# A two-layer graph attention kernel: the second layer's linear map centred on chip, sums of squares on ScalarE for the last two units, and new queues for the last unit

## The edit

Without its mean over the outputs, the linear map of layer 1 gives rows of context with mean zero. The kernel now subtracts, in unit 1, each weight row's mean over the outputs, and the bias row's, on chip. With that the context's mean drops out of layer 1's norm: no mean is subtracted, and no `layer_bias` is made. For units 6 and 7 (`squared`) the deviation comes from a sum of squares that ACT makes with `accum_out`, in place of `bn_stats` and `bn_aggr` on DVE. The hi/lo split of layer 1's linear weights moves from unit 0 to unit 1, behind the centring. In the last unit graph 2 now goes DVE (affine), ACT (relu), POOL (residual), and is normalised by DVE as the last one; graph 3 goes wholly through DVE.

```diff
+    def squared(u):
+        return u >= LAST - 1
-        END_ORDER = [0, 1, 2, 3]
-        ACT_ENDS, DVE_ENDS = [0, 1, 2], [3]
+        END_ORDER = [0, 1, 3, 2]
+        ACT_ENDS, DVE_ENDS = [0, 1], [3, 2]
-        POOL_RES, DVE_RES = [0, 1], [2, 3]
+        POOL_RES, DVE_RES = [0, 1, 2], [3]
...
+            def square(u, b):
...
+                src = ctx_bank(b)[:, 0:H] if u == LAST else y[n][:, b, 0:H]
+                nc.scalar.activation(warm[:, 0:H], src, ACT.Square, accum_out=ss[n][:, b:b + 1]).then_inc(ss_done, 1)
...
                 if u == 0:
-                    for kind in range(3):
+                    for kind in range(2):
                         weights_high(1, kind)
+                if u == 1:
+                    weights_high(1, 2)
...
# ACT, end of the last unit
             attention_high(u, 2)
             linear_high(u, 3)
-            output_norm(v, [0])
-            output_norm(v, [1])
-            output_norm(v, [2])
-            output_norm(v, [3])
+            relu_out(1)
             end_norm(0)
+            square(u, 2)
+            square(u, 3)
             end_norm(1)
-            end_norm(2)
+            relu_out(2)
...
+            def centre(c):
+                rows = raw_w[2][:, c, :] if c < HC else b_lin[1]
...
+                nc.vector.bn_stats(centre_stat[:, c, :], rows).then_inc(centre_stats_done, 1)
...
+                nc.vector.bn_aggr(centre_mv[:, c, :], centre_stat[:, c, :]).then_inc(centre_mv_done, 1)
...
+                nc.vector.tensor_scalar(rows, rows, centre_mv[:, c, 0:1], None, ALU.subtract).then_inc(centred, 1)
...
-                    nc.vector.scalar_tensor_tensor(context_of(u, b, slice(0, H)), context_of(u, b, slice(0, H)),
-                                                   mv[n][:, b, 0:1], a_row, ALU.subtract, ALU.mult).then_inc(scale_a_done, 1)
+                    nc.vector.tensor_tensor(context_of(u, b, slice(0, H)), context_of(u, b, slice(0, H)), a_row,
+                                            ALU.mult).then_inc(scale_a_done, 1)
...
# DVE, each group k of unit u
+                    if u == 1 and k <= HC:
+                        centre(k)
+                    if u == 1 and k == NG - 1:
+                        weights_low(1, 2)
...
                 if u == 0:
-                    for kind in range(3):
+                    for kind in range(2):
                         weights_low(1, kind)
...
# DVE, end of the last unit
             linear_low_last(3)
-            layer_stats(u, 2)
+            output_bias(u, 0)
             output_stats(u, 1)
-            layer_moments(u, 2)
-            layer_stats(u, 3)
+            output_moments(u, 1)
+            layer_eps(u, 2)
             scale_a(u, [2])
+            layer_eps(u, 3)
+            scale_a(u, [3])
             layer_den(u, 2)
-            layer_moments(u, 3)
-            output_moments(u, 1)
             layer_scale(u, 2)
-            scale_a(u, [3])
+            output_bias(u, 1)
             affine(u, [2])
-            output_bias(u, 0)
             layer_den(u, 3)
-            add_residual(u, [2])
             layer_scale(u, 3)
-            output_bias(u, 1)
-            output_stats(u, 2)
             affine(u, [3])
-            output_moments(u, 2)
             add_residual(u, [3])
-            output_bias(u, 2)
             output_stats(u, 3)
             output_moments(u, 3)
+            output_stats(u, 2)
+            output_moments(u, 2)
             end_norm(3)
+            end_norm(2)
```

More of the change, by code:

```diff
@@ L51, in gnn_attention_resnorm_kernel @@
     LN_EPS, SUM_EPS, OUT_EPS = 1e-3, 1e-10, 1e-5
-    DDOF = float(np.sqrt(H / (H - 1.0)))
+    DDOF, ROOT = float(np.sqrt(H / (H - 1.0))), float(np.sqrt(1.0 / (H - 1.0)))
     x_q = x_nat.rearrange("(q b) s h -> q s b h", b=QB)
@@ L366, in stats_o_count, with ss_count @@
             return QB * before(u, 1) + (END_ORDER.index(b) if u == LAST else b) + 1
-        def bias_count(u, i):
-            return sum(any(by_gpsimd(v, b) for b in bs) for v in range(u + 1) for m, bs in enumerate(norm_parts(v)) if (v, m) <= (u, i))
+        def ss_count(u, b):
+            return QB * (u - (LAST - 1)) + b + 1
         def out_parts(u):
@@ L690, in weights_high @@
             def weights_high(l, kind):
-                act.wait_ge(w_loaded[l, kind], 16)
+                if (l, kind) == (1, 2):
+                    act.wait_ge(centred, HC)
+                else:
+                    act.wait_ge(w_loaded[l, kind], 16)
                 nc.scalar.activation(w_hi(l, kind), raw_w[kind], ACT.Copy).then_inc(w_hi_done, 1)
@@ L712, in bias_high @@
             def bias_high():
-                act.wait_ge(tab_loaded, 16)
+                act.wait_ge(centred, HC + 1)
                 nc.scalar.activation(bias_hi[:, :], b_lin[1], ACT.Copy).then_inc(bias_hi_done, 1)
@@ L757, in relu_out @@
                 n = LAST % 2
-                act.wait_ge(pool_affine_done, path_count(LAST, b, True))
-                nc.scalar.activation(y[n][:, b, 0:H], y[n][:, b, 0:H], ACT.Relu).then_inc(relu_out_done, 1)
+                if by_gpsimd(LAST, b):
+                    act.wait_ge(pool_affine_done, path_count(LAST, b, True))
+                else:
+                    act.wait_ge(affine_done, path_count(LAST, b, False))
+                src = y[n][:, b, 0:H] if by_gpsimd(LAST, b) else ctx_bank(b)[:, 0:H]
+                nc.scalar.activation(y[n][:, b, 0:H], src, ACT.Relu).then_inc(relu_out_done, 1)
             def normalise(u, b):
@@ L764, in normalise @@
                     act.wait_ge(out_stored, 16 * (before(u - 2, 1) + 1))
-                act.wait_ge(nb_done, bias_count(u, norm_part_of(u, b)))
+                act.wait_ge(k_done, norm_count(u, norm_part_of(u, b)))
                 src = ctx_bank(b)[:, 0:H] if u == LAST else y[n][:, b, 0:H]
-                nc.scalar.activation(y[n][:, b, 0:H], src, ACT.Identity, bias=nb_ln[n][:, b:b + 1],
-                                     scale=k_ln[n][:, b:b + 1]).then_inc(act_z_done, 1)
+                nc.scalar.activation(y[n][:, b, 0:H], src, ACT.Copy, scale=k_ln[n][:, b:b + 1]).then_inc(act_z_done, 1)
+            def square(u, b):
+                n = u % 2
+                if u == LAST:
+                    act.wait_ge(ctx_done, QB * u + b + 1)
+                else:
+                    act.wait_ge(y_done, QB * u + b + 1)
+                if (u, b) != (LAST - 1, 0):
+                    act.wait_ge(ss_done, ss_count(u, b) - 1)
+                src = ctx_bank(b)[:, 0:H] if u == LAST else y[n][:, b, 0:H]
+                nc.scalar.activation(warm[:, 0:H], src, ACT.Square, accum_out=ss[n][:, b:b + 1]).then_inc(ss_done, 1)
             for j in range(W0_BY_ACT):
@@ L809, in _ @@
             sides_high(u, 1)
+            square(v, 0)
             take_context(v, 2)
+            square(v, 1)
             sides_high(u, 2)
             take_context(v, 3)
-            output_norm(v - 1, [1])
+            square(v, 2)
             sides_high(u, 3)
-            output_norm(v - 1, [2])
+            square(v, 3)
             sides_high(u, 4)
-            output_norm(v - 1, [3])
+            normalise(v, 1)
             sides_high(u, 5)
-            normalise(v, 1)
-            linear_high(u, 0)
             normalise(v, 2)
             normalise(v, 3)
+            linear_high(u, 0)
+            output_norm(v - 1, [1])
             exponentials(u, 0)
+            output_norm(v - 1, [2])
             linear_high(u, 1)
@@ L827, in _ @@
             sides_high(u, 7)
+            output_norm(v - 1, [3])
+            square(u, 0)
             sides_high(u, 8)
+            square(u, 1)
+            normalise(u, 0)
             sides_high(u, 9)
-            normalise(u, 0)
             normalise(u, 1)
+            output_norm(v, [0])
+            output_norm(v, [1])
             sides_high(u, 10)
+            linear_high(u, 2)
             sides_high(u, 11)
-            linear_high(u, 2)
             relu_out(0)
+            output_norm(v, [2])
+            output_norm(v, [3])
             exponentials(u, 1)
             exponentials(u, 2)
-            relu_out(1)
             attention_high(u, 1)
@@ L882, in sides_low @@
                                         ALU.subtract).then_inc(g_lo_done, 1)
+            def centre(c):
+                rows = raw_w[2][:, c, :] if c < HC else b_lin[1]
+                if c < HC:
+                    dve.wait_ge(w_loaded[1, 2], 16)
+                else:
+                    dve.wait_ge(tab_loaded, 16)
+                nc.vector.bn_stats(centre_stat[:, c, :], rows).then_inc(centre_stats_done, 1)
+                dve.wait_ge(centre_stats_done, c + 1)
+                nc.vector.bn_aggr(centre_mv[:, c, :], centre_stat[:, c, :]).then_inc(centre_mv_done, 1)
+                dve.wait_ge(centre_mv_done, c + 1)
+                nc.vector.tensor_scalar(rows, rows, centre_mv[:, c, 0:1], None, ALU.subtract).then_inc(centred, 1)
             def linear_sum(u, b):
                 if b == 0 and before(u, layer(u)) == 0:
```

(84 more changed lines are left out.)

12 lines of the change are left out of this document (7 added, 5 removed).

## The program it belongs to

```python
def _layer_norm(z, a, b, eps=0.001):
    mu = jnp.mean(z, axis=-1, keepdims=True)
    sigma = jnp.std(z, axis=-1, keepdims=True, ddof=1)
    return (z - mu) / (sigma + eps) * a + b
h = x
for l in range(2):
    m_left = jnp.einsum('bsh,oh->bso', h, W_left[l])
    m_right = jnp.einsum('bsh,oh->bso', h, W_right[l])
    u_left = jnp.einsum('bih,bjh->bij', h, m_left) / temper
    u_right = jnp.einsum('bih,bjh->bij', h, m_right) / temper
    u = u_left * adj_tri + u_left * diag_mask + u_right * jnp.swapaxes(adj_tri, 1, 2)
    delta_exp_u = jnp.exp(u) * adj
    attention = delta_exp_u / (jnp.sum(delta_exp_u, axis=2, keepdims=True) + 1e-10)
    h_lin = jnp.einsum('bsh,oh->bso', h, W_lin[l]) + b_lin[l]
    ctx = jnp.matmul(attention, h_lin)
    h = jax.nn.relu(_layer_norm(ctx, ln_a[l], ln_b[l]))
out = _layernorm(x + h)          # mean and variance over the last axis, eps 1e-5
```

## The kernel as it stood

| | |
|---|---|
| time, median of 2 runs | 222.59 us (221.41 to 223.77) |
| the profiled execution's own time | 221.57 us |
| its span, slowest core | 219.8 us (cores from 218.7 to 219.8) |
| PE busy | 206.7 us, 94% |
| DVE busy | 162.0 us, 74% |
| ACT busy | 112.3 us, 51% |
| POOL busy | 107.4 us, 49% |
| mean granted clock of TensorE | 0.984 |
| chain that ended last | PE 76%, DVE 14%, issue 3%, DMA 3%, ACT 2% |

### Its profile

How to read it: one execution, slowest core, us unless ns; L and a number is a source line. 1 busy time by engine, 2 the same in 40 slices (tenths; PEclk the granted TensorE clock), 3 DMA queues, 4 the chain that set the end, 5 groups by cost and what they waited for, 6 DMA issues and landing times.

```text
span 219.8 us, 3327 instructions; the slowest of 8 cores (218.7 to 219.8 us)
## 1 busy us (share of the span) xinstructions
PE 206.7 (94%) x1171; PEld 185.0 (84%) x1171; DVE 162.0 (74%) x359; ACT 112.3 (51%) x208; POOL 107.4 (49%) x117
## 2 busy tenths in 40 slices
PE   7799999999999999999999999999999999999920
PEld 2589998899889998899888997899888998999810
DVE  2648887479644886479679954669689986999994
ACT  3549616432649126432569118770578227752761
POOL 2006825562454513362339592274239654397941
PEclk9999999999999999999999999999999999999985
DMA  5999920300224003230223001900220035120033
GB/s 124 272 307 323 303 83 0 98 1 0 63 82 146 1 18 82 57 132 0 66 64 115 0 0 50 230 10 0 56 79 12 0 92 199 74 72 0 0 143 143
DMA packets 11408, 19.22 MB, mean 87 GB/s; under 512 B 1792, under 2 KB 8960, under 8 KB 11392
## 3 DMA queue, kind: packets, MB, share of 16 engines
q1 hardware_dynamic: 11104, 18.82, 28.4%
q10 hardware_dynamic: 288, 0.20, 0.4%
HBM read 12.72 MB, written 3.15 MB: 72 GB/s over the span
## 4 chain that ended last, share of the span: by engine, by line
PE 76%; DVE 14%; issue 3%; DMA 3%; ACT 2%; POOLq 0%; POOL 0%; ACTq 0%; DVEq 0%
PE ps_r L484 17%; PE ps_r L485 17%; PE ps_r L483 17%; PE ps_u L483 4%; PE ps_u L484 4%; PE ps_u L485 4%; DMA z_t<-w_flat 3%; PE ps_c L589 2%; PE ps_c L591 2%; PE ps_c L590 2%; DVE stat_o L1028 2%; DVE y L1020 2%; PE ps_r L530 1%; DVE y L1006 1%; DVE lin L892 1%
## 5 line engine op out<-in xcount | busy, mean ns | idle before, releaser
L1226 POOL TENSOR_TENSOR lin_lo<-lin,lin_hi 128x384 fp32r<-128x384 f32 x30 | 31.9, 1077 | 51.0 <-ACT lin_hi L710 51.0
L484 PE MATMUL ps_r<-h_lo,ws_hi 128*128 128x512 f32 (+1 forms) x144 | 52.4, 364 | 0.0
L485 PE MATMUL ps_r<-h_hi,ws_lo 128*128 128x512 f32 (+1 forms) x144 | 52.3, 363 | 0.0
L483 PE MATMUL ps_r<-h_hi,ws_hi 128*128 128x512 f32 (+1 forms) x144 | 52.3, 363 | 0.0
L881 DVE TENSOR_TENSOR g_lo<-ps_r,g_hi 128x512 fp32r<-128x512 f32 (+1 forms) x52 | 31.9, 624 | 27.4 <-ACT g_hi L700 27.3
L700 ACT ACTIVATE g_hi<-ps_r 128x512 fp32r<-128x512 f32 (+1 forms) x52 | 28.0, 546 | 21.5 <-PE ps_r L485 19.4
L1221 POOL TENSOR_TENSOR h_lo<-h,h_hi 128x512 fp32r<-128x512 f32 x21 | 28.1, 1351 | 18.0 <-ACT h_hi L670 18.0
L710 ACT ACTIVATE lin_hi<-lin 128x384 fp32r<-128x384 f32 x31 | 15.5, 523 | 35.8 <-DVE lin L892 35.8
L483 PE MATMUL ps_r<-wl_hi,h_hi 128*128 128x384 f32 x96 | 32.2, 335 | 0.0
L484 PE MATMUL ps_r<-wl_lo,h_hi 128*128 128x384 f32 x96 | 32.2, 335 | 0.0
L485 PE MATMUL ps_r<-wl_hi,h_lo 128*128 128x384 f32 x96 | 32.1, 335 | 0.0
(11 more groups left out here) (112 smaller groups left out, 376.9 us busy)
## 6 DMA issues: line engine op xcount, KB each, us to landing
h<-z_t SPq DMA_DIRECT2D x64, 48.0 KB, 1.9
h<-x_t SPq DMA_DIRECT2D x3, 768.0 KB, 7.5
x_res<-x_nat SPq DMA_DIRECT2D x3, 768.0 KB, 7.4
out<-y SPq DMA_DIRECT2D x2, 768.0 KB, 4.9
y<-w_lin_t SPq DMA_DIRECT2D x2, 576.0 KB, 8.3
masks<-adj_pair SPq DMA_DIRECT2D x4, 256.0 KB, 3.1
adj_nat<-adj_pair SPq DMA_DIRECT2D x4, 256.0 KB, 4.4
h<-x_t SPq DMA_DIRECT2D x3, 256.0 KB, 6.5
```

The costliest lines, as they stand in the source:

```text
L483: pe.matmul(out_ap, a_hi, b_hi, start=first, stop=False)
L484: pe.matmul(out_ap, a_hi, b_lo, start=False, stop=False)
L485: return pe.matmul(out_ap, a_lo, b_hi, start=False, stop=last)
L1226: nc.gpsimd.tensor_tensor(lin_lo[u % 2][:, b, :], lin32[:, b, :], lin_hi[u % 2][:, b, 0:H].bitcast(fp32), ALU.subtract).then_inc(lin_lo_do ...
```

## Timing with the edit

The kernel now needs 3.4% more time.

Before: 221.98 us, median of 10 runs (221.41 to 223.77). Changed: 229.97 us, median of 11 runs (228.99 to 231.91). The ratio is 1.034, with a 95% interval of 1.030 to 1.038: the change made the kernel slower by 8 us. The cores' spans were 218.7 to 219.8 us before and are 225.4 to 228.1 us now. These runs had a mean granted clock of 0.96 to 0.99. On the chips of the experiments most cores were granted 0.81 from 20 to some 165 us and the full clock around the last unit, so there the kernel before takes 241.2 us, and each experiment is compared with it by a ratio.

The account below looks back on a forecast made before the run. PE was taken to bound the kernel until near 210 us, then a chain through DVE and POOL to 217.49. From 222.59 us, -0.8 at the end and +0.4 in unit 1 gave 222.1 us, range 220.2 to 224.2.

Parts of the forecast that it names:

- the first one: 196 to 204 us: DVE and PE are both full, so DVE work leaving this stretch buys hardly any time.
- The gain at the end: Last unit's end: bn_stats, moments and a residual leave DVE, two squares join ACT; end near 216.7, not 217.49: 0.8 us.
- Unit 1's cost: Unit 1: centrings and weights' low part on DVE delay the attention's low part; PE stalls 0 to 1 us, say 0.4.
- The strongest other side named: Unit 1: DVE's queue runs later than counted, context and linear sums hold PE some 2.5 us, giving 224.3 us.
- 222.59: Whole kernel: the time in us from which the prediction subtracted its net gain of 0.4 us.

Follow-up runs that it names:

- four repairs together: Changed kernel with unit 5's normalisations early, unit 6's two late, POOL's graph 1 deviation before graph 0's ln_a product, DVE's unit 6 bias later: 244.73 us, ratio 1.016.

## Afterwards

### Why the prediction was wrong

The prediction was 222.1 us, within 220.2 to 224.2. The time is 229.97 us against 221.98 us before.

The main cause is the new order of the last unit's queues on ACT, DVE and POOL. Which single places in it cost how much is not split up by the runs. With the order of before put back and the centring and all eight squares kept, the kernel took 240.22 us on a chip where the kernel before took 241.15 us and the changed one 247.44 us. So the new order costs 7.2 us there, and the rest of the change is worth a gain of 0.9 us. That chip granted most cores a clock of 0.81 in the middle of the kernel. At full clock the profiles put 6.4 of 8.3 us behind unit 6's exponential, where the last unit's queues run; the other 1.9 us come last below.

The step that failed is the first one. It held that PE bounds the kernel until the last unit's products end near 210 us and that, as both DVE and PE (7.96 of 8 us) are full in 196 to 204 us, the DVE work that leaves this stretch buys hardly any time. That the removed work buys little fits the gain of 0.9 us. But the step treats the stretch as one where work is only removed. The change also moved other work in it, and the sum put that at nothing without a reason. It measured 3.8 us between the last unit's two exponentials and 1.4 us from there to PE's end, which came at 217.34 us and not at 210.18. PE was full there before because ACT's and DVE's queues fed it in time. In the changed kernel unit 5's output normalisations stand further back, so its store is issued at 200.38 us and not at 190.31; ACT waits 1.87 us for it to land. Through in-order queues this reaches the sides' group 10, the last but one that the last scores need: ACT makes its high part at 209.37 us, some 4 us after PE has finished the group. PE waits 3.48 us. Neither link alone is the cause: with the store early the kernel took 1.023 times the time of before, with unit 6's normalisations behind group 10 it was 1.024, with both of these edits 1.015, beside 1.027 for the changed kernel. With the store early 1.8 of the 3.8 us were left, but 1.7 us were lost up to the last unit's first exponential.

The Trainium skill, PSUM — Partial Sum Buffer, section "Engine vs sequencer instructions", says that the queues of ScalarE, VectorE and GpSimdE are strict FIFO. The trace agrees: POOL made graph 1's deviation at 205.60 us, although its input was ready at 202.1, as it stood behind a product that had waited 3.17 us for ACT.

The clock adds to it, and the prediction had no term for that. Behind PE's wait, in 212 to 214 us, the granted clock is 0.50 (1.2 GHz), and the last linear map's products start every 0.32 us in place of 0.17. The 11 products cost about 1.5 us more; the stretch from the last exponential to PE's end grew by 1.4 us, and by 0.6 to 1.5 us over the eight cores. With the two edits of ACT's queue PE stood for 1.5 us and the clock stayed at 1.00. The length of the pause alone does not decide it: with only the store early PE stood for 1.9 us on all cores, and the clock fell to 0.50 on six and stayed at 1.00 on two; with only unit 6's normalisations late one core stood for 3.02 us and kept its full clock. The Trainium skill, TensorE: Matmul & The Clock Gate, section "What's actually happening", says that the throttled state is the default and activity releases it. The fall to 0.50 behind a pause agrees; the core that kept its clock behind 3.02 us shows that not every pause brings that state back.

The gain at the end, forecast as 0.8 us, came out as a loss of 1.2 us: 8.5 us from PE's end to DVE's end, before 7.3. The forecast let the squares of graphs 2 and 3 start as soon as their context was there, and end some 1.1 us behind PE. In the changed queue they stand behind graph 0's final normalisation. That needs the power that POOL takes of graph 0's variance, which stands behind POOL's residual of graph 1, and this waits for a relu that stands in ACT's queue behind the last linear map's high part. So the square of graph 2 starts at 218.78 us, 1.4 us after PE's last product of all, and the second one ends 2.7 us after it. With the old order, and the squares ahead of all normalisations, they end 0.6 us behind PE and the whole stretch is 6.5 us: the gain of 0.8 us that was forecast exists. From the second square to DVE's end it takes 5.8 us in the changed kernel and 5.9 us with the old order, so the place of the squares lost the gain, and the new route over graph 2 neither won nor lost anything that can be seen.

Unit 1's cost was forecast as 0.4 us of PE waiting for the attention's low part. The linear sum came 1.5 us later and not 3; the weights' low part took 1.36 us and not 2.17. The attention's low part ended at 57.53 us in place of 57.01, in time for PE, whose context product started at 58.85 us. That step overestimated the delay and looked at the wrong consumer. The turned block of layer 0 leaves DVE 0.5 us later, and on the profiled core ACT then waits 4.22 us for the last of the 16 block moves, before 0.80; unit 6's exponential is 1.9 us later. That the load of the next input, issued right behind the last move, takes its bandwidth is argued only: it stood there before too, and before one core of eight also waited 2.99 us. All eight cores of the changed kernel wait there for 2.6 to 4.2 us, and only the three with more than 4 us are late at unit 6. At the lower clock the centring alone cost nothing (ratio 1.000). At full clock few cores speak: with the centring taken out of the changed kernel two cores were 1 and 3 us shorter, but with centring, squares and the old order two cores were no longer than before (218.3 and 219.4 us against 218.7 and 219.7). How much of the 1.9 us is the centring's stays open.

The strongest other side named, unit 1's queue holding PE for 2.5 us (224.3 us in all), was the right direction at the wrong place and too small. A slip without weight: 222.59 less 0.4 is 222.2, not 222.1.

### What to carry to other kernels

When a change puts an in-order queue in a new order, cost each moved instruction twice: by its duration, and by what stands behind it until its input comes. A store that a later write must wait for is such an input. Test a new order apart from the arithmetic change that made it possible: here, at the lower clock, the arithmetic gave 0.9 us and the new order took 7.2. And single repairs of a tangled order show little, since the next place in the queues takes over: four repairs together still left a ratio of 1.016. So compare with the whole old order first.

### What the runs showed of the hardware that was not expected

- On the chips of the experiments the granted clock was 0.81 over 20 to 160 us on all cores but a few, and 1.00 around the last unit. With that the kernel before took 241.2 us, and 222 us with a mean of 0.98. The Trainium skill, TensorE: Matmul & The Clock Gate, section "Seeing it yourself", tells of a peak-current limiter that takes a whole die to 13/16; the 0.81 agrees, the whole die does not: in a run of the changed kernel cores 0 and 1 had 1.00 throughout 20 to 160 us, and cores 2 and 3 of the same die 0.81. In that state the centring's cost in the middle could not be seen.
- The same subtraction of 128x1152 values took DVE 2.17 us in unit 0 and 1.36 us in unit 1. The traces show what differs: in unit 0 POOL was in the middle of two subtractions on SBUF when DVE's began at 27.83 us (first line, kernel before), and in unit 1 DVE's began first, at 46.70 us, and POOL's subtraction behind it took 2.00 us in place of 1.29 (second line, changed kernel). On all eight cores it is 2.16 to 2.44 us in unit 0 and 1.36 us in unit 1. So DVE's price of an instruction can hang on what POOL does at its start.

```profile
25.51 3.27 POOL L1226 TENSOR_TENSOR lin_lo<-lin,lin_hi 128x384 fp32r<-128x384 f32 x2 [0.91 <-ACT lin_hi L710]
...
47.21 2.00 POOL L1263 TENSOR_TENSOR h_lo<-h,h_hi 128x512 fp32r<-128x512 f32 x1
```

- A square with `accum_out` is two instructions in the trace: 0.49 us on PSUM or 0.53 us on SBUF, and an ACTIVATION_READ_ACCUMULATOR of 0.2 us. With their overlap they hold ACT for 0.51 us (SBUF) to 0.65 us (PSUM) from start to the next start; a `bn_stats` of 0.55 us holds DVE for 0.47.
- PE's full clock can be lost by a short wait: 0.50 over 212 to 214 us, behind a stretch (208 to 210 us) without a product, though PE had been busy for 19.71 of the 20 us ahead of 207 us. A pause of 1.9 us was followed by 0.50 on six cores and by 1.00 on two, and one of 3.02 us by 1.00. What decides it stays open.
